# The maximum of d over partitions by TensorE and VectorE instead of GpSimd's partition_all_reduce, in a two-layer graph-attention kernel

## The chip, the cores and the metric

The kernel runs on one core of a Trainium2 chip. The metric is the device time of one execution in microseconds. The engines are TensorE (PE in the profile, with its weight loads as PEld), VectorE (DVE), ScalarE (ACT), GpSimd (POOL) and SyncE (SP, which here only issues DMAs). Each has an instruction queue of its own and works in order; they meet at semaphores.

## The reference, cut to what matters

The input is 32 graphs of 256 nodes with 384 features, and an adjacency matrix for each. Two residual layers follow one another. Layer 0 is masked softmax attention with 6 heads behind a layer norm. Layer 1 is the one that changes:

```python
h = jnp.einsum('bnd,ade->bane', feat_in, W)          # 12 heads of 32
th = jnp.tanh(h)
attn_src = jnp.einsum('bane,aeo->bano', th, w_src)   # s, one number a node and head
attn_dst = jnp.einsum('bane,aeo->bano', th, w_dst)   # d
attn = attn_src + jnp.swapaxes(attn_dst, 2, 3)       # s_i + d_j
attn = jnp.where(attn >= 0, attn, LEAKY_ALPHA * attn)
attn = jnp.where(~adj[:, None, :, :], -999.0, attn)
attn = jax.nn.softmax(attn, axis=-1)
feat_out = jnp.einsum('banm,bame->bane', attn, h) + b
# then elu, a sigmoid gate against feat_in, and the residual sum
```

The kernel needs, for each graph and head, the largest d over the 256 nodes. It keeps the exponentials in range with it. Nodes lie on partitions, two tiles of 128 to a graph, so this maximum runs over partitions.

## The kernel before, in words

The 32 graphs are worked in 16 pairs. Four tiles of 128 nodes (`T`) make a pair. The kernel is a software pipeline over pairs: in one round it runs layer 0 of pair p0, the first part of layer 1 of the pair before (p1), the rest of layer 1 of the pair before that (p2), and loads for the next one. Each engine has one body function, and the order of work in it is written out by hand: first 10 slots (the projections of layer 0, beside the rest of layer 1), then 15 steps. In each two steps layer 0 goes through one head of a graph pair: scores on TensorE (L411), row maxima on VectorE (L704), exponentials on ScalarE (L871), normalisation (L712, L715, L860), transposes on TensorE (L425), their copies on ScalarE (L892) and the context product (L442).

Layer 1 is spread over the same steps. In steps 0 and 1 TensorE projects h, in steps 2 to 5 the gate (the matmuls of L338 to L340, one tile in a step, added by VectorE in L720). ScalarE makes tanh, GpSimd multiplies by w_src and w_dst (L1020, L1021), VectorE sums to s and d (L723). Then:

- step 3 (`PREPARE`), VectorE: L726 takes the larger d of a graph's two tiles, 128 partitions x 24 columns (`dmax2`); L730 to L734 follow. GpSimd waits for it and runs `partition_all_reduce` (L998), which leaves the maximum in every partition (`dmax`).
- step 4, VectorE: L738 to L744 wait for `dmax` and make the arguments of the exponentials. ScalarE takes them (L895 to L897).
- steps 5, 7, 9, 11 (`FACTORS`), one tile each: VectorE (L753 to L756) and GpSimd (L1011) fill the two halves of `G`; ScalarE copies it to bf16 (L907); VectorE subtracts (L766); ScalarE (L901) and GpSimd (L1003) make the two remainders in `X`. These queues are in order, so what stands behind L907 on ScalarE, layer 0's next exponentials too, waits with it.
- step 7: TensorE transposes the parts of s (L517); from step 9 on it spreads them to rows (L358), VectorE compares them (L583) and TensorE gathers (L389).

PSUM has 8 banks. `_banks` deals banks 5, 6 and 7 in turn to the uses of layer 1 up to the transposed s; later 5 holds the spread rows, and 6 and 7 the sums. A use of a bank waits for the reader of the use before it. The lines around the old reduction are

```python
            if p1 is not None and s == PREPARE:                       # GpSimd, L995
                pool.wait_ge(dm_done.sem, dm_done.upto(p1, 1))
                settle(pool)
                nc.gpsimd.partition_all_reduce(dmax[:, :], dmax2[:, :], P, ...).then_inc(dmax_done.sem, 1)
            ...
            if p1 is not None and s == PREPARE + 1:                   # VectorE, L735
                dve.wait_ge(dmax_done.sem, dmax_done.upto(p1, 1))
```

Of the kernel before, what the change touches and what calls it, by code (L numbers as in the profile page):

```python
# [49 lines left out]
SD_STEPS = (1, 1, 2, 3)  # L50
PREPARE = 3
S_STEP = 7
FACTORS = (5, 7, 9, 11)
# [64 lines left out]
def _banks():  # L118
# [9 lines left out]
    layer1 = []  # L128
    for s in range(STEPS):
        layer1 += [("h", t) for t in at(H_STEPS, s)] + [("gate", t) for t in at(GATE_STEPS, s)]  # L130
    layer1 += [("sT", 0)]
    layer1 = [(x, 5 + n % 3) for n, x in enumerate(layer1)]
# [18 lines left out]
def graph_layers(nc, x, adj, adjT, Wq, Wk, Wv, Wf, W1, HwT, bq, bk, bv, bf, gb, w_src, w_dst, Hb, out):  # L151
# [42 lines left out]
    sd = sb("sd", [P, T, 2 * AH])  # L194
    dmax2, dmax = sb("dmax2", [P, 2 * AH]), sb("dmax", [P, 2 * AH])
    s_rest = sb("s_rest", [P, T, AH])
# [28 lines left out]
    def sig(name, per):  # L225
        return Signal(nc, name, per)
# [20 lines left out]
    th_done, h1_done, gl_done, gate_done = sig("th_done", T), sig("h1_done", T), sig("gl_done", T), sig("gate_done", T)  # L247
    tw_done, sd_done, dm_done, dmax_done = sig("tw_done", T), sig("sd_done", T), sig("dm_done", 1), sig("dmax_done", 1)
    parts_done, sT_done = sig("parts_done", 1), sig("sT_done", 1)
# [18 lines left out]
    def read(name, k):  # L268
        return {
            "A": (lo_done, k + 1), "Q": (q_done, k + 1), "K": (k_done, k + 1), "V": (v_done, k + 1),  # L270
            "S": (exp_done, 2 * k + 2), "PT": (pt_done, k + 1), "D": (y_done, k + 1),
            "E": (lo2_done, k + 1), "h": (h1_done, k + 1), "gate": (gl_done, k + 1), "sT": (sT_done, 1),
            "SR": (m_done, k + 1), "acc": (acc_out, 2 * T),
        }[name]
# [75 lines left out]
    def tensor_body(pe, p0, p1, p2):  # L350
# [143 lines left out]
        for s in range(STEPS):  # L494
            if p0 is not None and s % 2 == 0 and s // 2 < HEADS2:
                scores(s // 2)
            for what, name, t in [("h", "W1", t) for t in at(H_STEPS, s)] + [("gate", "Hw", t) for t in at(GATE_STEPS, s)]:
                if p1 is not None:
                    if used_before(p1, what, t):
                        pe.wait_ge(*reader_done(p1, what, t))  # L500
                    for c in range(KC):
# [3 lines left out]
                        last = project(bank_of(what, t), name, t, c)  # L505
                    last.then_inc(use1.sem, 1)
            if p0 is not None and s % 2 == 0 and 0 < s // 2 <= HEADS2:
                probs_T(s - 2)
                probs_T(s - 1)
# [48 lines left out]
    def vector_body(dve, pn, p0, p1, p2):  # L558
# [3 lines left out]
        d4 = d_of.rearrange(by_graph, c=2)  # L562
        D4 = dmax[:, :].rearrange("p (g h) -> p g h", g=2).unsqueeze(2).broadcast_to([P, 2, 2, AH])
        if pn is not None:
# [132 lines left out]
        for s in range(STEPS):  # L697
# [10 lines left out]
            if p0 is not None and s % 2 == 1 and s < UNITS:  # L708
# [5 lines left out]
                for n in (s - 1, s):  # L714
                    nc.vector.tensor_scalar(probs[:, n % 4, 1, :], probs[:, n % 4, 1, :], rinv[:, n % 4, 1:2], None,  # L715
                                            ALU.mult).then_inc(pn1_done.sem, 1)
            for t in at(GATE_STEPS, s) if p1 is not None else ():
                dve.wait_ge(use1.sem, use1.upto(p1, filled("gate", t)))
                o = bank_of("gate", t)
                nc.vector.tensor_tensor(gl[:, t, :], o[:, 0:H], Hb_b[:, :], ALU.add).then_inc(gl_done.sem, 1)  # L720
# [3 lines left out]
            if p1 is not None and s == PREPARE:  # L724
                dve.wait_ge(sd_done.sem, sd_done.upto(p1, T))
                nc.vector.tensor_tensor(dmax2[:, :].rearrange("p (g h) -> p g h", g=2), d4[:, :, 0, :],  # L726
                                        d4[:, :, 1, :], ALU.max).then_inc(dm_done.sem, 1)
# [7 lines left out]
            if p1 is not None and s == PREPARE + 1:  # L735

                dve.wait_ge(dmax_done.sem, dmax_done.upto(p1, 1))
                chain_d1.link(dve, nc.vector.tensor_tensor(u_sb[:, :, :].rearrange(by_graph, c=2),  # L738
# [190 lines left out]
    def gpsimd_body(pool, pn, p0, p1, p2):  # L929
# [57 lines left out]
        for s in range(STEPS):  # L987
            if p1 is not None and s == HY_STEP:
# [4 lines left out]
                for t in range(T):  # L993
                    nc.gpsimd.tensor_tensor(hy[:, t, :], hr[:, t, :], y[:, t, :], ALU.add).then_inc(hy_done.sem, 1)  # L994
            if p1 is not None and s == PREPARE:  # L995
                pool.wait_ge(dm_done.sem, dm_done.upto(p1, 1))
                settle(pool)
                nc.gpsimd.partition_all_reduce(dmax[:, :], dmax2[:, :], P, bass.bass_isa.ReduceOp.max).then_inc(dmax_done.sem, 1)  # L998
            if p1 is not None and s - MIDDLE in FACTORS:
# [31 lines left out]
    with block:  # L1031
# [66 lines left out]
        def _(pool):  # L1098
# [4 lines left out]
            nc.gpsimd.memset(sT[:, :], 0.0).then_inc(set_up, 1)  # L1103
            pool.wait_ge(set_up, 4)
            nc.gpsimd.affine_select(out=ident[:, :], in_=ident[:, :], compare_op=ALU.not_equal, fill=1.0, base=0,
                                    pattern=[[-1, P]], channel_multiplier=1).then_inc(set_up, 1)
            pool.wait_ge(set_up, 5)
            nc.gpsimd.tensor_copy(ident_b[:, :], ident[:, :]).then_inc(set_up, 1)
            pool.wait_ge(set_up, 6)
            pool.nop().then_inc(consts.sem, 1)  # L1110
            gpsimd_body(pool, 0, None, None, None)
            for j in range(3):
                nc.gpsimd.affine_select(out=sel[:, :, :], in_=sel[:, :, :], compare_op=ALU.not_equal, fill=1.0,
                                        base=-AH * j, pattern=[[-1, AH], [0, P]], channel_multiplier=1).then_inc(set_up, 1)
                pool.wait_ge(set_up, 7 + j)
            pool.wait_ge(rows_in.sem, 16 * 8)
# [39 lines left out]
```

## Time and profile before

| | |
|---|---|
| median of 3 runs | 1846.22 us (1845.89 to 1853.79) |
| the profiled execution | 1841.43 us, its span 1839.6 us |
| busy of the span | PE 77%, PEld 61%, DVE 67%, ACT 50%, POOL 39% |
| mean granted TensorE clock | 0.89 of full speed |

The span runs from the first to the last instruction. A busy share is an average over a pair's stages, which differ much; no engine is full. In the rows, a number in square brackets behind an instruction is how long its engine stood idle before it, with the instruction that released it; "issue" stands there where the profile shows no releaser.

### The profile page before, as it was taken

Reading aid. Unit: us, or ns where it says so; the run is one execution under the profiler, and the core shown is the slowest. Engines: PE = TensorE matmul, PEld = TensorE weight load, DVE = VectorE, ACT = ScalarE, POOL = GpSimd, SP = SyncE. Lnnn points to the kernel's source line nnn. Section 1 sums busy time; section 2 is a strip of 40 time slices with the busy share of each in tenths; the row PEclk is TensorE's granted clock in tenths of the full one; section 3 lists DMA queues with packets and bytes.
Section 4 is the critical chain, followed back from the end, with each engine's and each line's share of the span. In section 5 each row is a group of like instructions: output and inputs, shape, how many; then the busy total and the mean of one; then the engine's idle time right before and its main releaser. Section 6 shows DMA issues by size and latency. Waiting matters only on the chain.

```text
span 1839.6 us, 34873 instructions
## 1 busy us (share of the span) xinstructions
PE 1407.6 (77%) x11824; PEld 1120.1 (61%) x11872; DVE 1226.3 (67%) x3016; ACT 914.0 (50%) x2183; POOL 724.4 (39%) x813
## 2 busy tenths in 40 slices
PE   5696878779696796878779687886969779596644
PEld 4484746657485674746657475764847557374544
DVE  3356757668675675757668675776767677676747
ACT  3555363645536365463645636355563636536231
POOL 4033434435243353524335343343524335343434
PEclk9897989979798997989989898898989889898866
DMA  4000100001000010100001000010100001000000
GB/s 138 1 24 1 39 4 12 30 1 40 0 29 11 0 40 0 40 0 20 20 0 40 0 29 11 0 40 0 40 0 20 20 0 40 0 20 1 1 18 18
DMA packets 37644, 34.27 MB, mean 19 GB/s; under 512 B 18400, under 2 KB 37600, under 8 KB 37600
## 3 DMA queue, kind: packets, MB, share of 16 engines
q1 hardware_dynamic: 37600, 33.71, 5.9%
q8 instruction: 24, 0.39, 0.1%
q14 instruction: 20, 0.16, 0.0%
HBM read 21.12 MB, written 12.58 MB: 18 GB/s over the span
## 4 chain that ended last, share of the span: by engine, by line
issue 49%; POOL 22%; PE 12%; DVE 9%; ACT 5%; POOLq 1%; DMA 1%; SPq 0%; ACTq 0%; DVEq 0%
DVE Mp L583 3%; POOL part L939 3%; POOL X L1003 2%; POOL G L1011 2%; POOL hy L994 2%; POOL h L968 2%; PE bank L338 2%; POOL xb L974 2%; PE bank L339 2%; ACT probs L871 2%; PE bank L340 2%; POOL h L945 2%; POOL G L1021 2%; POOL G L1020 1%; PE bank L442 1%
## 5 line engine op out<-in xcount | busy, mean ns | idle before, releaser
L583 DVE SCALAR_TENSOR_TENSOR Mp<-bank,d_neg,adj_n 128x256 bf16<-128x256 f32 x768 | 317.3, 476 | 38.8 <-PE bank L358 38.6
L442 PE MATMUL bank<-probsT,v_sb 128*64 128x256 f32 x768 | 140.0, 499 | 188.0 <-ACT probsT L892 188.0
L871 ACT ACTIVATE probs<-bank,nmax 128x256 f32<-128x256 f32 x384 | 176.7, 473 | 120.9 <-DVE nmax L704 120.6
L1003 POOL TENSOR_TENSOR X<-G,X 128x792 bf16<-128x792 f32 x64 | 109.3, 1708 | 303.2 <-ACT X L901 303.2
L704 DVE TENSOR_REDUCE nmax<-bank 128x2 f32<-128x512 f32 x192 | 123.4, 685 | 123.0 <-PE bank L411 122.9
L442 PEld LDWEIGHTS bank<-probsT,v_sb 128*64 128x64 f32 x768 | 57.9, 169 | 237.2 <-ACT probsT L892 204.0
L389 PEld LDWEIGHTS bank<-X,Mp 128*128 128x128 bf16 x4608 | 181.0, 105 | 30.5 <-issue 16.0
L389 PE MATMUL bank<-X,Mp 128*128 128x66 bf16 x4608 | 194.8, 204 | 4.4 <-DVE Mp L583 4.4
L358 PE MATMUL bank<-sT,sel 128*128 128x256 bf16 x384 | 79.6, 291 | 144.8 <-DVE Mp L583 125.3
L939 POOL TENSOR_TENSOR part<-part 128x198 f32<-128x198 f32 x128 | 75.8, 613 | 214.1 <-DVE part L604 214.1
L907 ACT ACTIVATE X<-G 128x792 bf16<-128x792 f32 x64 | 55.2, 863 | 173.2 <-POOL G L1011 173.2
L358 PEld LDWEIGHTS bank<-sT,sel 128*128 128x128 bf16 x384 | 25.9, 100 | 162.6 <-DVE Mp L583 142.0
L411 PE MATMUL bank<-kT,qT 64*128 64x256 f32 x768 | 124.8, 449 | 0.0
L806 ACT ACTIVATE hT_hi<-bank 128x512 fp32r<-128x512 f32 x48 | 25.9, 596 | 192.9 <-PE bank L458 192.8
L602 DVE TENSOR_TENSOR part<-bank,a_neg 128x198 f32<-128x198 f32 x128 | 45.7, 357 | 110.2 <-PE bank L389 110.1
L425 PE MATMUL bank<-ident,probs 128*128 128x128 f32 x768 | 105.4, 281 | 16.8 <-ACT probs L860 16.8
L945 POOL TENSOR_TENSOR h<-h,gb_b 128x384 f32<-128x384 f32 x64 | 70.0, 1113 | 115.7 <-DVE h L616 115.7
L411 PEld LDWEIGHTS bank<-kT,qT 64*128 64x128 f32 x768 | 75.8, 214 | 58.9 <-issue 52.2
L425 PEld LDWEIGHTS bank<-ident,probs 128*128 128x128 f32 x768 | 87.0, 144 | 40.5 <-issue 18.9
L641 DVE SCALAR_TENSOR_TENSOR hT_lo<-bank,bv_c,hT_hi 128x512 fp32r<-128x512 f32 x48 | 35.9, 748 | 110.3 <-ACT hT_hi L800 110.3
L835 ACT ACTIVATE qT<-bank,bq_c 128x512 f32<-128x512 f32 x48 | 33.0, 688 | 151.6 <-PE bank L340 151.6
L892 ACT ACTIVATE probsT<-bank 128x512 f32<-128x512 f32 x192 | 104.9, 610 | 2.3 <-PE bank L425 2.3
(142 smaller groups left out, 4047.0 us busy)
## 6 DMA issues: line engine op xcount, KB each, us to landing
x_sb<-in_x SPq DMA_DIRECT2D x16, 768.0 KB, 4.7
out<-hy SPq DMA_DIRECT2D x32, 384.0 KB, 2.4
adj_u<-in_adj SPq DMA_DIRECT2D x16, 128.0 KB, 4.5
adjT_u<-in_adjT SPq DMA_DIRECT2D x16, 128.0 KB, 2.5
y<-in_Wq SPq DMA_DIRECT2D x1, 576.0 KB, 5.9
hr<-in_Wk SPq DMA_DIRECT2D x1, 576.0 KB, 9.4
hy<-in_Wv SPq DMA_DIRECT2D x1, 576.0 KB, 9.4
gl<-in_Wf SPq DMA_DIRECT2D x1, 576.0 KB, 10.3
```

Source lines behind the costliest of these rows:

```text
L358: last = nc.tensor.matmul(o[:, k * NODES:(k + 1) * NODES], sel[:, head + k, :], sT[:, g * NODES:(g + 1) * NODES], start=True, stop=True)
L389: last = nc.tensor.matmul(o, Mp[:, n % 2, k, j, seg(i)], X[:, 2 * g + j, part, :, head + k, :], start=False, stop=False, skip_group_check= ...
L411: last = nc.tensor.matmul(o[side][:, q * NODES:(q + 1) * NODES], qT[rows, c, seg(2 * g + q)], kT[rows, c, g * NODES:(g + 1) * NODES], star ...
L425: last = nc.tensor.transpose(o[:, k * NODES + q * P:k * NODES + (q + 1) * P], probs[:, n % 4, q, seg(k)], ident[:, :])
L442: last = nc.tensor.matmul(ctx[side * HD:(side + 1) * HD, g * NODES:(g + 1) * NODES], v_sb[:, 2 * g + k, head * HD:(head + 1) * HD], probsT ...
L583: last = nc.vector.scalar_tensor_tensor(Mp[:, n % 2, k, j, :], o[:, k * NODES:(k + 1) * NODES], d_neg[:, t, head + k:head + k + 1], adj_n[ ...
L704: nc.vector.tensor_reduce(nmax[:, n % 4, :], o[:, :].rearrange("p (q k) -> p q k", q=2), AX.X, ALU.max, negate=True).then_inc(max_done.sem, 1)
L871: nc.scalar.activation(probs[:, n % 4, q, :], o[:, q * NODES:(q + 1) * NODES], ACT.Exp, bias=nmax[:, n % 4, q:q + 1], accum_out=rsum[:, n ...
L892: nc.scalar.activation(probsT[:, n % 4, :, :].rearrange("p k q -> p (k q)"), o[:, :], ACT.Copy).then_inc(pt_done.sem, 1)
L939: nc.gpsimd.tensor_tensor(part1[:, i, :, :].rearrange(flat), part1[:, i, :, :].rearrange(flat), part2[:, i, :, :].rearrange(flat), ALU.add ...
L945: nc.gpsimd.tensor_tensor(h1[:, t, :, :], h1[:, t, :, :], gb_b[:, :].unsqueeze(1).broadcast_to([P, AH, OD]), ALU.add).then_inc(v1_done.sem, 1)
L1003: nc.gpsimd.tensor_tensor(X[:, t, 2, :, :, :].rearrange(f3), G[:, t % 2, :, :, :].rearrange(f3), X[:, t, 1, :, :, :].rearrange(f3), ALU.su ...
```

## The change

The reduction over partitions leaves GpSimd. `dmax2` becomes 128 x 128, zero outside its first 24 columns. In step 4 (`TOP_STEP`) TensorE transposes it into PSUM ("dT"), behind the scores and ahead of that step's gate product. VectorE takes the maximum of each row, 128 numbers (`top_c`, column h of d now on partition h), and multiplies the first 24 columns of the identity by it, row by row (`top_diag`). TensorE, behind the gate product, multiplies by a matrix of ones ("top"): every partition then has the 24 maxima, in PSUM, and L738 and L744 read them there. The two uses join the dealing of banks: dT takes 5, top takes 7, the third gate tile goes from 5 to 6, the fourth from 6 to 5, and the transposed s from 7 to 6. Two memsets are added to GpSimd's set-up.

```diff
 def _banks():
     for s in range(STEPS):
+        layer1 += [("dT", 0)] * (s == TOP_STEP)
         layer1 += [("h", t) for t in at(H_STEPS, s)] + [("gate", t) for t in at(GATE_STEPS, s)]
+        layer1 += [("top", 0)] * (s == TOP_STEP)
...
 tensor_body, step s, behind scores(s // 2)
+            if p1 is not None and s == TOP_STEP:
+                if used_before(p1, "dT", 0):
+                    pe.wait_ge(*reader_done(p1, "dT", 0))
+                pe.wait_ge(dm_done.sem, dm_done.upto(p1, 1))
+                nc.tensor.transpose(bank_of("dT", 0)[:, 0:P], dmax2[:, :], ident[:, :]).then_inc(use1.sem, 1)
             (h and gate products of this step)
+            if p1 is not None and s == TOP_STEP:
+                if used_before(p1, "top", 0):
+                    pe.wait_ge(*reader_done(p1, "top", 0))
+                pe.wait_ge(diag_done.sem, diag_done.upto(p1, 1))
+                nc.tensor.matmul(bank_of("top", 0)[:, 0:2 * AH], ones[:, :], top_diag[:, :],
+                                 start=True, stop=True).then_inc(use1.sem, 1)
...
 vector_body, step s, behind the row maxima of layer 0 and ahead of the gate's sum
+            if p1 is not None and s == TOP_STEP:
+                dve.wait_ge(use1.sem, use1.upto(p1, filled("dT", 0)))
+                chain_d1.link(dve, nc.vector.tensor_reduce(top_c[:, :], bank_of("dT", 0)[:, 0:P], AX.X, ALU.max), p1)
+                nc.vector.tensor_scalar(top_diag[:, :], ident[:, 0:2 * AH], top_c[:, 0:1], None,
+                                        ALU.mult).then_inc(diag_done.sem, 1)
...
-                dve.wait_ge(dmax_done.sem, dmax_done.upto(p1, 1))
+                dve.wait_ge(use1.sem, use1.upto(p1, filled("top", 0)))
...
 gpsimd_body
-            if p1 is not None and s == PREPARE:
-                pool.wait_ge(dm_done.sem, dm_done.upto(p1, 1))
-                settle(pool)
-                nc.gpsimd.partition_all_reduce(dmax[:, :], dmax2[:, :], P, bass.bass_isa.ReduceOp.max).then_inc(dmax_done.sem, 1)
...
+            nc.gpsimd.memset(dmax2[:, :], 0.0).then_inc(set_up, 1)
+            nc.gpsimd.memset(ones[:, :], 1.0).then_inc(set_up, 1)
```

## Rows read from the trace of the kernel before

**Rows 1.** List of waits: engine, line, releaser, us in total, times, longest.
```profile
POOL dmax L998 <- issue: 131.4, 16, 8.6
POOL G L1011 <- issue: 112.2, 16, 7.5
DVE u_sb L738 <- POOL dmax L998: 48.3, 16, 5.1
POOL mask L956 <- issue: 39.6, 1, 39.6
PEld bank L358 <- DVE Mp L583: 142.0, 91, 3.0
```
**Rows 2.** L998 and L1011 by line, 890 to 940 us: ns min/median/max, first and last start.
```profile
L998 POOLq MODIFY_POOL_CONFIG  x2: 11/11/11, 900.0 to 900.0; - x2
L1011 POOLq MODIFY_POOL_CONFIG  x2: 100/100/100, 906.0 to 906.0; - x2
```
**Rows 3.** Timeline of a middle pair, steps 3 to 6: start us, us, engine, line.
```profile
899.40 0.18 DVE L726 TENSOR_TENSOR dmax<-sd 128x24 f32<-128x24 f32 x1
...
899.76 1.14 PE L411 MATMUL bank<-kT,qT 64*128 64x256 f32 x8
...
900.92 1.29 DVE L704 TENSOR_REDUCE nmax<-bank 128x2 f32<-128x512 f32 x2 [0.44 <-PE bank L411]
...
902.32 0.34 PE L340 MATMUL bank<-Hw_hi,hT_lo 128*128 128x384 f32 x1
...
902.70 0.56 DVE L720 TENSOR_TENSOR gl<-bank,Hb_b 128x384 f32<-128x384 f32 x1 [0.49 <-PE bank L340]
...
904.79 0.34 PE L340 MATMUL bank<-Hw_hi,hT_lo 128*128 128x384 f32 x1
...
905.61 0.43 POOL L998 PARTITION_ALL_REDUCE dmax<-dmax  x1 [8.17 <-issue]
...
906.07 0.21 DVE L738 TENSOR_TENSOR u_sb<-sd,dmax 128x48 f32<-128x48 f32 x1 [2.81 <-POOL dmax L998]
...
906.61 1.13 PE L411 MATMUL bank<-kT,qT 64*128 64x256 f32 x8
...
907.45 0.32 ACT L897 ACTIVATE e_leak<-e_in,shift_c 128x48 f32<-128x48 f32 x1
907.66 0.55 DVE L720 TENSOR_TENSOR gl<-bank,Hb_b 128x384 f32<-128x384 f32 x1
...
908.63 1.09 PE L425 MATMUL bank<-ident,probs 128*128 128x128 f32 x8 [0.89 <-ACT probs L860]
...
908.76 0.17 DVE L756 COPY G<-e_leak 128x12 f32<-128x12 f32 x1
...
913.09 0.82 POOL L1011 TENSOR_TENSOR G<-h,e_leak 128x384 f32<-128x384 f32 x1 [7.05 <-issue]
914.00 0.86 ACT L907 ACTIVATE X<-G 128x792 bf16<-128x792 f32 x1 [5.02 <-POOL G L1011]
...
915.75 0.46 ACT L871 ACTIVATE probs<-bank,nmax 128x256 f32<-128x256 f32 x1
```
**Rows 4.** Timeline of the same pair, steps 6 to 8.
```profile
917.55 1.10 ACT L892 ACTIVATE probsT<-bank 128x512 f32<-128x512 f32 x2
...
918.51 0.90 ACT L901 ACTIVATE X<-G 128x792 bf16<-128x792 f32 x1
...
918.71 1.98 PE L442 MATMUL bank<-probsT,v_sb 128*64 128x256 f32 x8 [8.65 <-ACT probsT L892]
...
924.42 0.47 ACT L871 ACTIVATE probs<-bank,nmax 128x256 f32<-128x256 f32 x1 [1.02 <-DVE nmax L704]
```
**Rows 5.** Stretches: window, us, busy of each engine (instructions), granted clock, DMA, GB/s.
```profile
914.00:918.00 4.00, 0.00 (x0) 0.00 (x0) 1.89 (x4) 4.00 (x12) 0.00 (x0) 0.50 0.00 0
```
**Rows 6.** Timeline of the last pair, which has no layer 0 beside it.
```profile
1764.61 0.18 DVE L726 TENSOR_TENSOR dmax<-sd 128x24 f32<-128x24 f32 x1
...
1779.12 0.86 ACT L907 ACTIVATE X<-G 128x792 bf16<-128x792 f32 x1 [5.71 <-POOL G L1011]
```

More of the change, by code:

```diff
@@ L51 @@
 PREPARE = 3
+TOP_STEP = PREPARE + 1
 S_STEP = 7
@@ L194, in graph_layers @@
     sd = sb("sd", [P, T, 2 * AH])
-    dmax2, dmax = sb("dmax2", [P, 2 * AH]), sb("dmax", [P, 2 * AH])
+    dmax2, top_c, top_diag, ones = sb("dmax2", [P, P]), sb("top_c", [P, 1]), sb("top_diag", [P, 2 * AH]), sb("ones", [P, P])
     s_rest = sb("s_rest", [P, T, AH])
@@ L247, in graph_layers @@
     th_done, h1_done, gl_done, gate_done = sig("th_done", T), sig("h1_done", T), sig("gl_done", T), sig("gate_done", T)
-    tw_done, sd_done, dm_done, dmax_done = sig("tw_done", T), sig("sd_done", T), sig("dm_done", 1), sig("dmax_done", 1)
+    tw_done, sd_done, dm_done, diag_done = sig("tw_done", T), sig("sd_done", T), sig("dm_done", 1), sig("diag_done", 1)
     parts_done, sT_done = sig("parts_done", 1), sig("sT_done", 1)
@@ L272, in read @@
             "E": (lo2_done, k + 1), "h": (h1_done, k + 1), "gate": (gl_done, k + 1), "sT": (sT_done, 1),
+            "dT": (diag_done, 1), "top": (ein_done, 1),
             "SR": (m_done, k + 1), "acc": (acc_out, 2 * T),
@@ L562, in vector_body @@
         d4 = d_of.rearrange(by_graph, c=2)
-        D4 = dmax[:, :].rearrange("p (g h) -> p g h", g=2).unsqueeze(2).broadcast_to([P, 2, 2, AH])
+        D4 = bank_of("top", 0)[:, 0:2 * AH].rearrange("p (g h) -> p g h", g=2).unsqueeze(2).broadcast_to([P, 2, 2, AH])
         if pn is not None:
@@ L725, in vector_body @@
                 dve.wait_ge(sd_done.sem, sd_done.upto(p1, T))
-                nc.vector.tensor_tensor(dmax2[:, :].rearrange("p (g h) -> p g h", g=2), d4[:, :, 0, :],
+                nc.vector.tensor_tensor(dmax2[:, 0:2 * AH].rearrange("p (g h) -> p g h", g=2), d4[:, :, 0, :],
                                         d4[:, :, 1, :], ALU.max).then_inc(dm_done.sem, 1)
@@ L1103, in _ @@
             nc.gpsimd.memset(sT[:, :], 0.0).then_inc(set_up, 1)
-            pool.wait_ge(set_up, 4)
+            nc.gpsimd.memset(dmax2[:, :], 0.0).then_inc(set_up, 1)
+            nc.gpsimd.memset(ones[:, :], 1.0).then_inc(set_up, 1)
+            pool.wait_ge(set_up, 6)
             nc.gpsimd.affine_select(out=ident[:, :], in_=ident[:, :], compare_op=ALU.not_equal, fill=1.0, base=0,
                                     pattern=[[-1, P]], channel_multiplier=1).then_inc(set_up, 1)
-            pool.wait_ge(set_up, 5)
+            pool.wait_ge(set_up, 7)
             nc.gpsimd.tensor_copy(ident_b[:, :], ident[:, :]).then_inc(set_up, 1)
-            pool.wait_ge(set_up, 6)
+            pool.wait_ge(set_up, 8)
             pool.nop().then_inc(consts.sem, 1)
@@ L1114, in _ @@
                                         base=-AH * j, pattern=[[-1, AH], [0, P]], channel_multiplier=1).then_inc(set_up, 1)
-                pool.wait_ge(set_up, 7 + j)
+                pool.wait_ge(set_up, 9 + j)
             pool.wait_ge(rows_in.sem, 16 * 8)
```

## The prediction, made before the result was known

> **What bounds the kernel now.** I read the shares of the page first: no engine is full, so the time is in waits between engines, and the question is which of them stop the whole machine. The list of waits comes next. The reader sees there two holes on GpSimd with no releaser, 131.4 us ahead of the reduction and 112.2 us ahead of L1011, both exactly 16 times, once a pair, and VectorE's 48.3 us for the reduction [rows 1]. Then I took L998 and L1011 by line: beside each stands a pair of pool-configuration instructions, at 900.0 ahead of the reduction and at 906.0 behind it [rows 2]. The timeline of one middle pair shows what they do. VectorE has `dmax2` at 899.58 (899.40 + 0.18), GpSimd is configured at 900.0 and the reduction, 0.43 us long, starts at 905.61: 5.6 us of nothing. Behind it, GpSimd is configured at 906.0, ScalarE has finished the last exponential that L1011 needs at 907.77, and L1011 starts only at 913.09, 7.0 us after the configuration and 5.3 us after its data [rows 2, 3]. I read both holes as the exchange of GpSimd's code for the reduction and back.
>
> What they cost differs. Through the first hole TensorE has work: gate product, transposes, context, scores, almost without a gap from 899.76 to 907.74, and only VectorE stands still, for 2.81 us. Through the second everything stops: ScalarE waits 5.02 us at L907, and layer 0's exponentials and the copies of its transposes are queued behind it, so TensorE has nothing from 910.06 (918.71 - 8.65) to 918.71 [rows 3, 4]. This wait ends last in the stage, and it is the one that counts.
>
> **The change part by part**, in the same pair, with the clock of the trace.
>
> *The transpose on TensorE.* The scores end at 900.90 (899.76 + 1.14), 1.3 us after `dmax2`, so TensorE doesn't wait for it. Eight transposes of this shape take 1.09 us, 0.14 each; I add 0.14 to TensorE's queue [rows 3]. Its ends are nothing, if it slips into the queue's gaps, and 0.5, if it runs alone and none of its fill is hidden (some four of these steps).
>
> *Two instructions on VectorE.* The two row maxima of layer 0 end at 902.21, long after the transpose. The row maximum over 128 numbers has no row of its own: over 512 it is 0.645 (half of 1.29), the smallest VectorE instruction is 0.17. Nearest by its size is a quarter of the columns, between the two; I take 0.3. The product with the identity, 24 columns, is the 0.17 of L756. `top_diag` is there at 902.7, at the latest 903.1 [rows 3].
>
> *The product with ones.* TensorE gets to it when the gate product ends, 902.66 + 0.14 = 902.80, so it waits for nothing or for 0.3. Its own price lies between nothing and one transpose with its hand-over; I take 0.3 for wait and product together, and TensorE's queue is then 0.45 late from here on. The hand-over to VectorE is short: the gate product ends at 902.66 and L720 starts at 902.70 [rows 3].
>
> *VectorE's step 4.* The gate's sum takes 902.84 to 903.40, while top arrives at about 903.1. L738 starts at 903.45 instead of 906.07. Reading the maxima from PSUM may add some hundredths to L738 and L744.
>
> *ScalarE and GpSimd.* From L738 to the end of L897 it is 1.70 us now (907.77 - 906.07), so 905.15; ScalarE has the copies of two transposes ahead, which TensorE delivers 0.45 later, so I write 905.6. With no reduction there is no exchange of code: L1011 runs from 905.7 to 906.5. VectorE's half of G ends at 908.93 now, 1.27 after the start of the gate's sum at 907.66. That sum now follows the fourth gate tile, 905.13 + 0.45 = 905.6, and so the half of G ends at 906.9. L907 starts at 907.2 instead of 914.00, 6.8 us earlier [rows 3].
>
> *What is late next.* Layer 0's scores end at 907.74 + 0.45 = 908.2; the first row maximum is there at 908.85, the second at 909.5. ScalarE gets to the exponentials 1.75 after L907 starts (915.75 - 914.00), at 908.95. Both come together: the four take 1.8 (915.75 to 917.55), the copies 0.96, so L901 starts at 911.8 instead of 918.51 [rows 3, 4]. I write 6.6 us for a middle pair. From there on every engine stands as before, only earlier; the loads of x are far ahead and can't hold it. What is late next is layer 0's own chain from scores to exponentials, no longer GpSimd.
>
> *The last pair* has no layer 0. From L726 to L907 it is 14.5 us there and 14.6 in the middle pair [rows 3, 6]. With the new way the middle pair has 7.8 (899.40 to 907.2), 1.29 of it row maxima of layer 0 that the last pair lacks; so 6.5 there, and 8 us are won.
>
> *Banks and set-up.* The third gate tile, the fourth and the transposed s change banks; the reader of each bank's use before is done by then (for the fourth gate tile it is `top_diag`, for which TensorE has already waited at the product with ones), so I cost this at nothing. The two memsets stand in a set-up behind which GpSimd is idle for 39.6 us once [rows 1]; each is a third of L1011's columns, 0.82 us at most, and uncovered they would cost under 2 us in all.
>
> *Sum.* 15 x 6.6 + 8 = 107 us. The profiled execution took 1841.43, so 1734.4; the median of the runs is 4.8 above that execution, so the forecast is 1739.
>
> A rule stands against the second term. The Trainium skill, GPSIMD Engine Reference, section 2.1 Instruction dispatch, prices the first call to a freshly loaded kernel at about 6 us behind the configuration, with no instruction to see. By it the first hole is such a load (5.6 us here, and 16 times, not once). To the letter it speaks of the call to the newly loaded code, the reduction, and not of the plain tensor_tensor behind it; the sum without the second hole is the first rival.
>
> **The rivals.**
>
> *The second hole is not the reduction's.* GpSimd would then be slow to wake behind e_leak for a reason of its own, 5.3 us. L1011 would start at 905.6 + 5.3 = 910.9 instead of 913.09: 2.2 us a pair, in the last pair 4 at most, 37 in all, 1809 from the median. For it: no releaser is shown. Against it: 16 holes in 64 executions of L1011, each behind a reduction, and the configuration beside it [rows 1, 2].
>
> *The clock.* In the stretch in which TensorE stands still the granted clock is 0.50, the lower level of 1.2 GHz, and the context product behind it takes 1.98 us [rows 4, 5]. With the idle time cut from 8.65 to about 2 us the clock may stay at 2.4 GHz. What that gives is bounded by ScalarE's next wait for a row maximum, 1.02 us [rows 4]: 15 us more, 1724. Against it: 2 us of idleness are left, and I don't count on it.
>
> *Part of it is given back.* Only the stretch in which all engines stand still, 910.06 to 913.09, would stay won; what is earlier by more would meet a later wait of the same pair. 15 x 3.0 + 8 = 53, 1793. For it: ScalarE, VectorE and TensorE hand layer 0 around in a ring, and one late link is enough. Against it: nothing in the pair runs on a clock of its own.
>
> *Slower.* The new way has three hand-overs between TensorE and VectorE, on in-order queues that layer 0 needs. If each costs h, L738 starts at about 901.04 + 0.6 + 3h. L907 follows 2.8 later, and it is later than before from L738 at 911.2, so from h = 3.2 us. The longest of 91 waits of a weight load for VectorE is 3.0 [rows 1], and the bare hand-over above is 0.04. At h = 4 a pair loses 2.4 us: 15 x 2.4 = 36, 1882. The Trainium skill's GPSIMD Engine Reference, section 4.1 Engine selection, gives a reduction along partitions to GpSimd and would put the advantage on the old side; no run here has yet shown the other way.
>
> **How the numbers follow.** Forecast 0.64, the clock 0.17, given back 0.08, the second hole stays 0.06, slower 0.05. From 1716 to 1770 the forecast, with its unknown instructions (0.5 us a pair either way, and 2 us a pair for what I mis-order), and the clock's case are held; left out are the other three, 0.19. About 0.5%, 9 us, is what a measurement of this kernel can tell from no change. Faster holds the first four, 0.95; I halve the last between slower, 0.03, and same, 0.02.
>
> **What would show it.** Right: no configuration instruction on GpSimd, L1011's first tile within 0.2 us of L897's end, no "issue" wait there; L738's wait under 1 us; L907's first wait under 1 us; the context product's idle time near 2 us; a pair every 101.5 us instead of 108.2 (865.2 us from L726 of the middle pair to that of the last, 8 pairs on [rows 3, 6]). Wrong: a hole ahead of L1011 that stays near 5 us (the second hole is not the reduction's), or TensorE idle in step 4 ahead of the gate product or ahead of the product with ones (the hand-overs cost).

## The result, and the profile after

The changed kernel takes 1724.6 us, median of 4 runs (1721.18 to 1727.15). The kernel before took 1847.49 beside it (4 runs, 1845.89 to 1853.79). The ratio is 0.9328, with an interval from 0.9298 to 0.9357: 123 us faster, where 107 were forecast. The forecast of 1739.0 is 14.4 us too high, and the time lies inside the range from 1716 to 1770.

The profiled execution of the changed kernel took 1727.15 us, its span 1725.2, at a mean granted clock of 0.938 (1841.43, 1839.6 and 0.890 before). On its page TensorE, VectorE and ScalarE have larger shares of a shorter span, and 9 stands in nearly every slice of the granted clock:

```profile
span 1725.2 us, 34951 instructions
...
PE 1373.5 (80%) x11872; PEld 1099.6 (64%) x11920; DVE 1233.7 (72%) x3048; ACT 915.2 (53%) x2183; POOL 716.8 (42%) x799
...
PEclk9799999989999998999999999999999999999966
```

The list of waits answers to [rows 1] (engine, line, releaser, us in total, times, longest). Lines have moved: L1027 is the old L1011, L927 the old L907, L917 the old L897, L776 the old L756.

```profile
POOL G L1027 <- ACT e_leak L917: 128.9, 16, 8.4
...
ACT X L927 <- POOL G L1027: 92.6, 48, 2.6
...
ACT X L927 <- DVE G L776: 7.5, 16, 1.6
```

GpSimd's half of G still has 128.9 us of idle time ahead of it, but now with a releaser: ScalarE's last exponential. Both "issue" holes are gone, and so are the configuration instructions of [rows 2]. GpSimd is idle because its data are not there yet. Of ScalarE's wait ahead of the first tile of G, 5.02 us in [rows 3], there remain 7.5 us in all 16 pairs, 0.47 each, and VectorE ends them.

The timeline of the middle pair that answers to [rows 3, 4], and two lines of the last pair [rows 6]. L746 is the old L726, L758 the old L738, L921 the old L901, L446 the old L442. To lay the pair over that of before, add 47.65 us (`dmax2`: 851.75 and 899.40).

```profile
851.75 0.18 DVE L746 TENSOR_TENSOR dmax<-sd 128x24 f32<-128x24 f32 x1
...
853.17 0.33 PE L505 MATMUL bank<-ident,dmax 128*128 128x128 f32 x1
...
854.48 0.28 DVE L734 TENSOR_REDUCE top_c<-bank 128x1 f32<-128x128 f32 x1
...
854.79 0.24 DVE L735 TENSOR_SCALAR top_diag<-ident,top_c 128x24 f32<-128x24 f32 x1
...
855.18 0.37 PE L520 MATMUL bank<-top_diag,ones 128*128 128x24 f32 x2
...
855.59 0.20 DVE L758 TENSOR_TENSOR u_sb<-sd,bank 128x48 f32<-128x48 f32 x1
...
857.52 0.33 ACT L917 ACTIVATE e_leak<-e_in,shift_c 128x48 f32<-128x48 f32 x1
...
857.93 0.83 POOL L1027 TENSOR_TENSOR G<-h,e_leak 128x384 f32<-128x384 f32 x1 [8.17 <-ACT e_leak L917]
...
859.47 0.86 ACT L927 ACTIVATE X<-G 128x792 bf16<-128x792 f32 x1 [0.39 <-DVE G L776]
...
861.41 0.48 ACT L891 ACTIVATE probs<-bank,nmax 128x256 f32<-128x256 f32 x1
...
864.19 0.89 ACT L921 ACTIVATE X<-G 128x792 bf16<-128x792 f32 x1
...
864.38 1.97 PE L446 MATMUL bank<-probsT,v_sb 128*64 128x256 f32 x8 [2.37 <-ACT probsT L912]
...
869.20 0.48 ACT L891 ACTIVATE probs<-bank,nmax 128x256 f32<-128x256 f32 x1
...
872.17 1.08 PE L446 MATMUL bank<-probsT,v_sb 128*64 128x256 f32 x8 [2.49 <-ACT probsT L912]
...
1657.86 0.18 DVE L746 TENSOR_TENSOR dmax<-sd 128x24 f32<-128x24 f32 x1
...
1664.79 0.86 ACT L927 ACTIVATE X<-G 128x792 bf16<-128x792 f32 x1 [1.56 <-DVE G L776]
```

The maximum is ready at 855.55 (855.18 + 0.37), and VectorE uses it 0.04 us later, without a wait. GpSimd starts 0.08 us behind `e_leak` (857.52 + 0.33 = 857.85). L921 then stands 6.67 us earlier in its pair than before (918.51 - 864.19 - 47.65), and layer 0's next exponentials 7.57 us earlier (924.42 - 869.20 - 47.65). The extra 0.90 lies between those two. The granted clock in that stretch shows what differs there. First after (window, us, busy of PE, PEld, DVE, ACT, POOL with instructions, granted clock, DMA share, GB/s), in this pair from ahead of the context product of step 7 to behind that of step 9:

```profile
863.00:864.00 1.00, 0.00 (x0) 0.00 (x0) 0.96 (x4) 1.00 (x4) 0.00 (x0) 0.99 0.00 0
864.00:867.00 3.00, 2.29 (x9) 0.90 (x10) 0.89 (x4) 1.88 (x4) 1.84 (x2) 0.50 0.00 0
868.00:873.00 5.00, 2.51 (x24) 1.54 (x20) 3.97 (x11) 4.87 (x14) 0.06 (x1) 1.00 0.00 0
```

Then the same view of before, which goes on from [rows 5]:

```profile
918.00:924.00 6.00, 4.96 (x20) 2.50 (x22) 1.48 (x6) 3.54 (x7) 2.47 (x2) 0.51 0.00 0
924.00:926.00 2.00, 1.00 (x10) 0.70 (x7) 1.87 (x3) 1.58 (x7) 0.00 (x0) 1.00 0.00 0
```

Before, TensorE stood still for 8.65 us and then worked six more at the lower level (1.2 GHz). After, it stands still for 2.37 us in this pair, the clock still falls, and by 868 it is back at 2.4 GHz. The context product of step 7 is as slow as before (1.97 us), that of step 9 takes 1.08. The scores between the two, first before, then after, hold the extra 0.90: they start 6.68 us earlier (921.58 - 867.25 - 47.65) and are 0.89 shorter.

```profile
921.58 2.08 PE L411 MATMUL bank<-kT,qT 64*128 64x256 f32 x8
```

```profile
867.25 1.19 PE L415 MATMUL bank<-kT,qT 64*128 64x256 f32 x8
```

The middle pair is one of five here. In the other ten of the 15 pairs that have layer 0 beside them, the clock does not fall behind the same idle time, and the context product of step 7 takes 1.08; before, it took 1.97 or 1.98 in all 15. The next pair of the changed kernel shows it:

```profile
967.30 1.08 PE L446 MATMUL bank<-probsT,v_sb 128*64 128x256 f32 x8 [2.38 <-ACT probsT L912]
```

```profile
965.00:970.00 5.00, 2.54 (x18) 1.37 (x20) 2.77 (x8) 3.80 (x11) 1.92 (x2) 1.00 0.00 0
```

### The profile page after: what moved, and what is told of

It is laid out like the page before. It is cut to its first block, busy times and chain, and to the rows that moved or that the text cites. A ratio compares the mean times of both kernels' runs of the same rounds, so it can differ in the third digit from the quotient of the medians.

```text
span 1725.2 us, 34951 instructions
## 1 busy us (share of the span) xinstructions
PE 1373.5 (80%) x11872; PEld 1099.6 (64%) x11920; DVE 1233.7 (72%) x3048; ACT 915.2 (53%) x2183; POOL 716.8 (42%) x799
## 4 chain that ended last, share of the span: by engine, by line
issue 44%; POOL 24%; PE 17%; DVE 8%; ACT 6%; POOLq 1%; DMA 1%; SPq 0%; ACTq 0%; DVEq 0%
DVE Mp L598 3%; PE bank L342 3%; POOL X L1019 3%; PE bank L344 3%; PE bank L343 3%; POOL part L959 3%; POOL G L1027 3%; POOL hy L1014 2%; POOL h L988 2%; POOL xb L994 2%; POOL h L965 2%; ACT probs L891 2%; PE bank L446 2%; PE bank L415 2%; POOL G L1037 2%
## 5 line engine op out<-in xcount | busy, mean ns | idle before, releaser
L446 PE MATMUL bank<-probsT,v_sb 128*64 128x256 f32 x768 | 124.6, 453 | 95.0 <-ACT probsT L912 95.0
L393 PEld LDWEIGHTS bank<-X,Mp 128*128 128x128 bf16 x4608 | 170.6, 102 | 30.1 <-issue 15.8
L393 PE MATMUL bank<-X,Mp 128*128 128x66 bf16 x4608 | 184.8, 200 | 4.4 <-DVE Mp L598 4.4
L446 PEld LDWEIGHTS bank<-probsT,v_sb 128*64 128x64 f32 x768 | 53.0, 155 | 139.4 <-ACT probsT L912 111.4
L415 PE MATMUL bank<-kT,qT 64*128 64x256 f32 x768 | 119.9, 434 | 0.0
L927 ACT ACTIVATE X<-G 128x792 bf16<-128x792 f32 x64 | 55.4, 865 | 100.1 <-POOL G L1027 92.6
L1027 POOL TENSOR_TENSOR G<-h,e_leak 128x384 f32<-128x384 f32 x64 | 53.2, 832 | 128.9 <-ACT e_leak L917 128.9
L988 POOL TENSOR_TENSOR h<-h,hr 128x384 f32<-128x384 f32 x64 | 70.9, 1127 | 86.2 <-DVE h L638 86.2
L415 PEld LDWEIGHTS bank<-kT,qT 64*128 64x128 f32 x768 | 72.1, 203 | 52.6 <-issue 46.8
```

Of the source, the lines that this page charges most:

```text
L393: last = nc.tensor.matmul(o, Mp[:, n % 2, k, j, seg(i)], X[:, 2 * g + j, part, :, head + k, :], start=False, stop=False, skip_group_check= ...
L415: last = nc.tensor.matmul(o[side][:, q * NODES:(q + 1) * NODES], qT[rows, c, seg(2 * g + q)], kT[rows, c, g * NODES:(g + 1) * NODES], star ...
L446: last = nc.tensor.matmul(ctx[side * HD:(side + 1) * HD, g * NODES:(g + 1) * NODES], v_sb[:, 2 * g + k, head * HD:(head + 1) * HD], probsT ...
L988: nc.gpsimd.tensor_tensor(v, v, hr[:, t, :], ALU.subtract).then_inc(w1_done.sem, 1)
L1027: nc.gpsimd.tensor_tensor(G[:, t % 2, 1, :, 0:OD], h1[:, t, :, :], e_leak[:, t, :].unsqueeze(2).broadcast_to([P, AH, OD]), ALU.mult).then_ ...
```

## The experiments

Each ratio is to the kernel before, run on the same chip in the same group: 1841.78 us beside the first four, 1845.4 beside the next four, 1849.2 beside the last two. My theory: a reduction on GpSimd takes that engine away for some 13 us, because its code is exchanged on the way in and on the way back, and the way back holds up the whole machine. The main rivals: VectorE's wait for the result was the price; or the hole ahead of L1011 has nothing to do with the reduction.

**The reduction put back, its result unused.** The new route stays, and so no engine needs `dmax`.

```diff
+            if p1 is not None and s == PREPARE:                       # gpsimd_body
+                pool.wait_ge(dm_done.sem, dm_done.upto(p1, 1))
+                settle(pool)
+                nc.gpsimd.partition_all_reduce(dmax[:, :], dmax2[:, 0:2 * AH], P, ...).then_inc(dmax_done.sem, 1)
```

> The kernel after, with GpSimd's partition_all_reduce still run in step 3 at its old place; nothing reads its result. Theory (the reduction exchanges GpSimd's code, and the way back stops the pair at L1011): the first tile of G waits on GpSimd until some 13.7 us after dmax2 as before, so nearly the whole gain goes, 1830 to 1848 us, although VectorE no longer waits for the reduction. Rival (GpSimd is slow to wake for the first tile of G for a reason of its own, and the gain came by the way over TensorE): 1720 to 1735 us.

Measured: 1841.2 us, ratio 1.0002 (0.998 to 1.0025). The whole gain is gone. Its waits and the timeline of a middle pair:

```profile
POOL dmax L1022 <- issue: 131.6, 16, 8.9
...
POOL G L1035 <- issue: 110.1, 16, 7.7
```

```profile
896.24 0.18 DVE L750 TENSOR_TENSOR dmax<-sd 128x24 f32<-128x24 f32 x1
...
900.08 0.20 DVE L762 TENSOR_TENSOR u_sb<-sd,bank 128x48 f32<-128x48 f32 x1
...
902.01 0.33 ACT L921 ACTIVATE e_leak<-e_in,shift_c 128x48 f32<-128x48 f32 x1
...
902.42 0.43 POOL L1022 PARTITION_ALL_REDUCE dmax<-dmax  x1 [8.14 <-issue]
...
909.50 0.82 POOL L1035 TENSOR_TENSOR G<-h,e_leak 128x384 f32<-128x384 f32 x1 [6.65 <-issue]
...
910.41 0.86 ACT L931 ACTIVATE X<-G 128x792 bf16<-128x792 f32 x1 [6.86 <-POOL G L1035]
```

VectorE's wait is gone: L762 runs 3.84 us behind `dmax2`, where before it took 6.67 [rows 3]. That is worth nothing, since GpSimd is back only 13.26 us behind `dmax2` (909.50 - 896.24; 13.69 in [rows 3]), 7.16 after `e_leak`. ScalarE simply waits 6.86 us at L931 instead of 5.02. VectorE's wait was not the price as long as the second hole stood.

**Only the instruction behind the second hole moved.** In the kernel before, GpSimd's half of the first tile of G goes to VectorE; the reduction stays where it is.

```diff
+                if t == 0:                                            # vector_body, behind L753
+                    nc.vector.tensor_tensor(G[:, 0, 1, :, 0:OD], h1[:, 0, :, :],
+                                            e_leak[:, 0, :].unsqueeze(2).broadcast_to([P, AH, OD]), ALU.mult).then_inc(g2_done.sem, 1)
-            if p1 is not None and s in FACTORS:                       # gpsimd_body
+            if p1 is not None and s in FACTORS[1:]:
```

> The kernel before, with the second half of G of the pair's first tile multiplied on VectorE instead of GpSimd (L1011, tile 0 alone). The reduction and VectorE's wait for it stay; only what waited behind the second hole is freed. Theory (the second hole carries most): L907 about 4.4 us earlier a pair, 1777 us, 1760 to 1785. Rival (VectorE's wait for the reduction is the larger part): 1815 to 1840 us. If the hole only moves to the next GpSimd instruction and stops the pair there: 1840 or more.

Measured: 1768.89 us, ratio 0.960 (0.9561 to 0.9639), 73 us faster. The timeline of a middle pair:

```profile
870.34 0.18 DVE L726 TENSOR_TENSOR dmax<-sd 128x24 f32<-128x24 f32 x1
...
876.98 0.21 DVE L738 TENSOR_TENSOR u_sb<-sd,dmax 128x48 f32<-128x48 f32 x1 [2.77 <-POOL dmax L1001]
...
880.35 0.86 ACT L910 ACTIVATE X<-G 128x792 bf16<-128x792 f32 x1 [0.45 <-DVE G L759]
```

L910 stands 10.01 us behind `dmax2`, where L907 stood 14.60 behind it [rows 3]. VectorE's wait of 2.77 us is still there, and now it is on the path. A pair, from the first `dmax2` to the last by 15, takes 104.2 us here, 108.9 before and 101.4 after. So taking the second hole off the path is worth 4.7 us a pair, with 0.55 us more work on VectorE in it. The rest of the change is worth another 2.8. Of that, 2.2 are there at L904, which answers to L901: it stands 14.66 us behind `dmax2` here, L921 after 12.42 (means of 15 pairs). This fits VectorE's wait of 2.77 less the cost of the new route. The remaining 0.5 comes behind that place, where the granted clock differs: the context product of step 7 is slow (1.97 or 1.98) in all 15 pairs here, and in five after.

**TensorE kept busy in the stall, in the kernel before.** To see what the low clock costs by itself:

```diff
+                if p0 is not None:                                    # tensor_body, step 7, behind L517
+                    for _ in range(60):
+                        nc.tensor.transpose(bank[5][:, 384:512], ident[:, :], ident[:, :])
```

> The kernel before, with 60 transposes of the identity added on TensorE in step 7 of each pair that has layer 0 beside it, into columns that nothing reads, so that TensorE is at work through most of the 8.65 us in which it stood idle. The stall on GpSimd stays. Theory (part of the gain beyond the forecast is the clock that no longer falls in the stall): 0.7 to 1.5 us a pair, 1822 to 1837 us, and the context product behind the stall at 1.1 us instead of 1.98. Rival (the clock is worth nothing here, as ScalarE's queue hides it): 1843 to 1850 us.

Measured: 1833.53 us, ratio 0.9961 (0.9941 to 0.9981), 8 us faster. The timeline, whose `dmax2` starts at 898.61:

```profile
909.38 6.77 PE L521 MATMUL bank<-ident 128*128 128x128 f32 x60
...
912.19 0.82 POOL L1014 TENSOR_TENSOR G<-h,e_leak 128x384 f32<-128x384 f32 x1 [6.77 <-issue]
...
917.82 1.08 PE L442 MATMUL bank<-probsT,v_sb 128*64 128x256 f32 x8 [1.67 <-ACT probsT L895]
...
922.40 0.46 ACT L874 ACTIVATE probs<-bank,nmax 128x256 f32<-128x256 f32 x1
...
925.32 1.98 PE L442 MATMUL bank<-probsT,v_sb 128*64 128x256 f32 x8 [2.37 <-ACT probsT L895]
```

The hole is as long as ever, but the granted clock is 1.00 from 907 to 924, the context product takes 1.08 instead of 1.98 (in all 15 pairs), and the next exponentials stand 23.79 us behind `dmax2` instead of 25.02 [rows 4]: 1.2 won there. The clock then falls at the next idle stretch (925.32, 1.98), so about half of it is kept, 0.55 us a pair (8 over 15), a little under my 0.7 to 1.5.

**The new kernel without the reduction over partitions.** Its four instructions are left out, and every partition uses its own `dmax2` in place of the maximum.

```diff
-        D4 = bank_of("top", 0)[:, 0:2 * AH].rearrange("p (g h) -> p g h", g=2).unsqueeze(2).broadcast_to([P, 2, 2, AH])
+        D4 = dmax2[:, 0:2 * AH].rearrange("p (g h) -> p g h", g=2).unsqueeze(2).broadcast_to([P, 2, 2, AH])
...
-                dve.wait_ge(use1.sem, use1.upto(p1, filled("top", 0)))
+                dve.wait_ge(dm_done.sem, dm_done.upto(p1, 1))
```

> The kernel after, with the maximum over partitions left out: each partition uses its own maximum of the two tiles, so the transpose, the row maximum, the product with the identity and the product with ones are gone. It tells what the new way still costs. Theory (0.45 us of TensorE's queue a pair, nothing else): 1717 us, 1712 to 1721. Rival (all of it is hidden): 1722 to 1727. Rival (the chain of the four instructions is on the path in full, about 1.5 us a pair): 1695 to 1705.

Measured: 1712.79 us, ratio 0.9318 (0.9286 to 0.935). Its interval holds the changed kernel's ratio (0.9328 in the first comparison, 0.935 in the one below), so its time can't say what the route costs. Its trace gives a figure: L921 stands 11.86 us behind `dmax2` there and 12.42 in the changed kernel (means of 15 pairs), 0.56 later with the route. The next run asks the same by time.

**Each new instruction twice**, and the changed kernel once more beside it. The second row maximum and the second product with the identity wait for the first pair.

```diff
+                nc.tensor.transpose(bank_of("dT", 0)[:, 0:P], dmax2[:, :], ident[:, :])
...
+                nc.tensor.matmul(bank_of("top", 0)[:, 0:2 * AH], ones[:, :], top_diag[:, :], start=True, stop=True)
...
+                chain_d1.link(dve, nc.vector.tensor_scalar(top_diag[:, :], ident[:, 0:2 * AH], top_c[:, 0:1], None, ALU.mult), p1)
+                chain_d1.link(dve, nc.vector.tensor_reduce(top_c[:, :], bank_of("dT", 0)[:, 0:P], AX.X, ALU.max), p1)
```

> The kernel after, with each of the four new instructions done twice (transpose, row maximum, product with the identity, product with ones). Theory (TensorE's queue and VectorE's chain of step 4 are on the path with what they add, about 0.5 us a pair): 1732 us, 1728 to 1736. Rival (hidden): 1722 to 1727. Rival (each hand-over counts in full): 1745 or more.

> The kernel after, unchanged, beside the other three on one chip, as their measure: 1724 us, or the ratio 0.933 to the kernel before. No theory expects another time.

Measured: 1733.9 us doubled, ratio 0.9393 (0.9376 to 0.9409); 1725.16 unchanged, ratio 0.935 (0.9335 to 0.9366). The difference of 8.7 us is 0.54 a pair (over 16), as expected. So the new route is on the path, and one more of it costs less than half of the 1.22 us that its four instructions take in the timeline (0.33 + 0.28 + 0.24 + 0.37).

**TensorE kept busy in the changed kernel**, with 14 transposes of the identity in step 7 and 14 in step 9.

```diff
+                if p0 is not None:                                    # step 7; the same in step 9
+                    for _ in range(14):
+                        nc.tensor.transpose(bank[7][:, 384:512], ident[:, :], ident[:, :])
```

> The kernel after, with 14 transposes of the identity in TensorE's idle stretch of step 7 and 14 in that of step 9, into columns that nothing reads. Theory (the clock falls once in the first stretch, and most of it is hidden behind ScalarE's queue): 0.2 to 0.6 us a pair, 1714 to 1721 us. Rival (the clock still costs what the row of the context product shows, 0.9 us and more a pair): 1700 to 1712. Rival (the added work delays layer 0): 1726 or more.

Measured: 1720.22 us, ratio 0.9325 (0.9307 to 0.9343); mean granted clock 0.958 against 0.941 in the unchanged kernel beside it. It is 5 us faster, but the intervals just overlap (0.9335 and 0.9343): in the direction of the clock's share, and small. In the changed kernel nine of the 15 pairs have a slow context product in step 7 or 9 (five and four), here none has.

**GpSimd's order turned.** GpSimd makes its half of G for tile t + 1 ahead of the remainder of tile t.

```diff
             if p1 is not None and s in FACTORS:
                 t = FACTORS.index(s)
+                if t == 0:
+                    half_G(0)
+                if t < T - 1:
+                    half_G(t + 1)
...
 (the remainder of the tile before, L1019; then the old place of half_G)
-                nc.gpsimd.tensor_tensor(G[:, t % 2, 1, :, 0:OD], h1[:, t, :, :],
-                                        e_leak[:, t, :].unsqueeze(2).broadcast_to([P, AH, OD]), ALU.mult).then_inc(g2_done.sem, 1)
```

> The kernel after, with GpSimd's order in steps 5 to 11 turned: the second half of G of tile t+1 (L1027) ahead of the remainder of tile t (L1019) instead of behind it. With the reduction gone, ScalarE's copy L927 of tiles 1 to 3 waits some 1.9 us each for L1027, which stands behind a 1.7 us remainder. Theory (this queue is the next bound): 1 to 4 us a pair, 1660 to 1708 us. Rival (layer 0's chain from scores to exponentials takes its place at once): 1715 to 1727.

Measured: 1714.2 us, ratio 0.9289 (0.927 to 0.9308), 11 us better than the changed kernel, and short of what the theory gave (and 0.8 below the rival's 1715). The timeline shows what came late in place of GpSimd:

```profile
858.23 2.08 PE L415 MATMUL bank<-kT,qT 64*128 64x256 f32 x8
...
861.07 0.48 ACT L891 ACTIVATE probs<-bank,nmax 128x256 f32<-128x256 f32 x1 [1.77 <-DVE nmax L719]
...
869.01 0.48 ACT L891 ACTIVATE probs<-bank,nmax 128x256 f32<-128x256 f32 x1 [2.16 <-DVE nmax L719]
```

L927's waits for GpSimd are gone, but the scores take 2.08 us instead of 1.13 (in 11 of 15 pairs), and layer 0's exponentials wait for their row maxima. The low clock now ends last.

**Both together**: the turned order, and 18 and 14 transposes in steps 7 and 9, edits as in the two above.

> The kernel with GpSimd's order turned (e5_order), and 18 transposes of the identity in TensorE's idle stretch of step 7 and 14 in that of step 9, into columns that nothing reads. In e5_order ScalarE waits 1.77 and 2.16 us for row maxima behind matmuls at the lower clock, where in the kernel after GpSimd's queue hid them. Theory (the clock is the next bound there): 1 to 2 us a pair below e5_order, 1682 to 1700 us. Rival (TensorE's clock is no bound here either): 1708 to 1716.

Measured: 1683.13 us, ratio 0.9101 (0.9075 to 0.9127). This is the fastest of all the kernels, 2.5 points of the ratio below the changed kernel. The timeline and a stretch of the same pair:

```profile
838.72 2.18 PE L536 MATMUL bank<-ident 128*128 128x128 f32 x18
...
841.59 1.08 PE L446 MATMUL bank<-probsT,v_sb 128*64 128x256 f32 x8 [0.69 <-ACT probsT L918]
...
845.03 0.47 ACT L897 ACTIVATE probs<-bank,nmax 128x256 f32<-128x256 f32 x1 [0.74 <-DVE nmax L725]
```

```profile
838.52:842.52 4.00, 3.31 (x30) 2.52 (x28) 3.20 (x9) 4.00 (x13) 0.15 (x1) 1.00 0.00 0
```

The granted clock stays at 1.00 over the steps in which it fell before, and a pair takes 98.9 us. The transposes alone gave 5 us and the order alone 11; together they give 46 (0.935 - 0.9101 = 0.0249, of 1849.2). With the order alone the low clock ended last; with the transposes alone ScalarE's wait for GpSimd's half of G was still 92.8 us in 48 times, as in the changed kernel (92.6).

**A reduction early in the pair, of a constant.** In the changed kernel GpSimd reduces columns of the identity at the end of step 1; nothing waits for the result. If the way back were loaded when the next plain instruction is wanted, it would be as long as before; if it starts right behind the reduction, part of it should lie under work.

```diff
+            if p1 is not None and s == 1:                             # gpsimd_body
+                nc.gpsimd.partition_all_reduce(dmax[:, :], ident[:, 0:2 * AH], P, bass.bass_isa.ReduceOp.max)
```

> The kernel after, with a partition_all_reduce of a constant (24 columns of the identity; nothing reads its result) on GpSimd at the end of step 1, behind the last product with w_dst, some 2.3 us earlier than the old place and with nothing to wait for. Theory (each such reduction takes GpSimd away for some 13 us from the moment it is issued, whatever it waits for, and the pair pays what of this reaches past the exponentials): the first tile of G starts about 5 us later than in the kernel after instead of 7 to 8, 4.2 us a pair and a little for the clock, 1785 to 1800 us. Rival (the wait for dmax2 was part of the hole, and an early reduction is hidden): 1722 to 1735. Rival (the way back only begins when the next instruction for GpSimd is released, so its 5 to 7 us count in full): 1830 or more.

Measured: 1810.76 us, ratio 0.9775 (0.9738 to 0.9813), more than the 1785 to 1800 expected. First its configuration instructions by line, then its timeline, in a pair whose `dmax2` is at 891.92 and whose L1028 is the old L1011:

```profile
L1041 POOLq MODIFY_POOL_CONFIG  x2: 7/7/7, 890.1 to 890.2; - x2
...
L1028 POOLq MODIFY_POOL_CONFIG  x2: 100/100/100, 896.3 to 896.3; - x2
```

```profile
895.88 0.43 POOL L1041 PARTITION_ALL_REDUCE dmax<-ident  x1 [5.93 <-issue]
...
903.20 0.82 POOL L1028 TENSOR_TENSOR G<-h,e_leak 128x384 f32<-128x384 f32 x1 [6.89 <-issue]
```

Here the second configuration stands right behind the reduction, though L1028's data come at 898.02, 1.7 us later. From the first configuration to L1028 it is 13.1 us (890.1 to 903.20), as in [rows 2, 3] (900.0 to 913.09). L1028 stands 11.28 behind `dmax2`; in the changed kernel that is 6.18 (857.93 - 851.75). So it is 5.1 late, as the theory said, but a pair pays 5.5 (106.9 - 101.4), and I had priced 4.2. At the old L901 it is 4.5 late (mean of 15 pairs), and at layer 0's next exponentials 5.3: the context product of step 7 is slow again in all 15 pairs. The mechanism held; its price was short by what comes with the clock.

## Why the prediction came out as it did

*The two holes are the exchange of code.* That both belong to the reduction is shown. Without it both are gone in all 16 pairs; with an unused one both are back, 131.6 and 110.1 us; with an early one they move with it. The rival in which the second hole is not the reduction's (1809) falls. That the holes are filled with the loading of code is read from the configuration instructions at their start. No row shows the code itself: the DMA share is 0.00 from 899.90 to 905.60 and from 906.00 to 913.10 in the kernel before.

The way in takes 5.6 us in [rows 2, 3] (900.0 to 905.61) and 5.8 in the early reduction (890.1 to 895.88). The Trainium skill, GPSIMD Engine Reference, section 2.1 Instruction dispatch, prices the first call to a freshly loaded kernel at about 6 us, measured there as 5.95, and these rows agree with it on the way in. They show it at every reduction of the execution, and 6.9 to 7.1 us more between the second configuration and the plain instruction behind it (906.0 to 913.09, 896.3 to 903.20), without which the sum would have missed the larger part.

*The wait that counts is the second.* Right: taking the second away alone gave 73 us, taking VectorE's wait away alone gave nothing (1.0002). The prediction said nothing of what the first hole is worth after that; it is most of the other 2.8 us a pair.

*The new instructions.* The sum had L738 at 903.45 and it stands at 903.24 (855.59 + 47.65). The row maximum over 128, without a row of its own, was put at 0.3 and took 0.28. The product with the identity was put at 0.17 and took 0.24. The transpose waits for nothing, as forecast: it follows the scores. The product with ones starts 0.11 us behind the last gate matmul, which ends at 855.07, where 0 to 0.3 of wait was expected. TensorE's queue was put 0.45 late and is 0.54 late: its next transposes start at 855.39, and before at 902.50 (902.50 - 47.65 = 854.85). No hand-over costs anything near 3.2 us; the one to L758 is 0.04. The rival that forecast slower (1882) had the route right and the price wrong by far. Doubling the route costs 8.7 us in all.

The Trainium skill's GPSIMD Engine Reference, section 4.1 Engine selection, gives the reduction along partitions to GpSimd. For this shape, 128 x 24, the measurement goes the other way: the same kernel takes 1725 us without GpSimd's reduction and 1841 with it.

*The middle of the chain.* `e_leak` was forecast to end at 905.6 and ends at 905.5; L907 at 907.2 and it stands at 907.12; the exponentials at 908.95 and they stand at 909.06; L901 at 911.8 and it stands at 911.84. L901 is 6.67 us earlier, with 6.6 written down.

*"From there on every engine stands as before, only earlier."* This is the step that failed. It turned 6.6 us at L901 into 6.6 us a pair. From the first `dmax2` to the last, 15 intervals, it is 112.0 us less (1633.28 to 1521.26), 7.47 a pair. From the middle pair of [rows 3] to the last the forecast was one pair every 101.5 us, and it is 100.8 ((1657.86 - 851.75) / 8). So the term of 15 x 6.6 = 99 was in fact 112. By the trace of the repetition, whose pairs take 101.70, it was 108.

The missing 0.87 us a pair lies where the rival on the clock had put it. Its bound was 1.02 at ScalarE's next wait for a row maximum; there the gain grows from 6.67 to 7.57 us in the middle pair, and the wait of 1.02 is gone [rows 4]. The prediction didn't count on it, because 2 us of idleness were left. In ten of the 15 pairs the clock does stay up over them. In the other five it falls, but it comes back sooner: in the middle pair it is at the upper level by 868 instead of 924 - 47.65 = 876.35. I had not asked when it comes back.

This table has the same places in several of the kernels: mean us behind the pair's `dmax2`, over the 15 pairs with layer 0 beside them, and in how many of these the context product of step 7 is slow (over 1.9 us).

| kernel | L901 | next exponentials | between the two | next `dmax2` | slow in |
|---|---|---|---|---|---|
| before | 19.12 | 24.86 | 5.74 | 108.89 | 15 |
| changed, with the unused reduction | 18.99 | 24.43 | 5.44 | 108.51 | 15 |
| half of the first G on VectorE | 14.66 | 20.17 | 5.51 | 104.20 | 15 |
| early reduction of a constant | 16.90 | 22.63 | 5.73 | 106.88 | 15 |
| before, with 60 transposes | 19.04 | 23.83 | 4.79 | 108.08 | 0 |
| changed | 12.42 | 17.29 | 4.87 | 101.42 | 5 |
| changed, repeated | 12.42 | 17.26 | 4.84 | 101.70 | 4 |
| changed, with 14 and 14 transposes | 12.41 | 17.20 | 4.79 | 101.22 | 0 |

Wherever the clock falls in every pair, the exponentials come 5.4 to 5.7 us behind L901, with the hole on the path or off it. Where it falls in five pairs or fewer, they come 4.8 to 4.9 behind it, with the hole left in too. So up to the next exponentials the 0.87 (5.74 - 4.87) is shown to be the clock's. What a pair keeps of it to its end is less sure: in the kernel before, full clock in that stretch wins 1.0 there, 0.8 a pair by the trace (108.89 - 108.08) and 0.55 by the medians.

So the forecast had the cause of the two holes and the chain up to L901 right, with L901 itself within 0.1 us, and put the clock's part at nothing. Its range held the time because it was drawn to hold the rival on the clock too. That this rival's 1724 is met to 0.6 us is in part luck: the profiled execution of before lies 6.1 us below its median (1847.49 - 1841.43), that of after 2.6 above (1727.15 - 1724.6).

*The last pair.* 8 us were forecast; behind the last `dmax2` the execution is 7.65 shorter (75.0 to 67.3). From `dmax2` to L927 it is 6.93 (1664.79 - 1657.86) instead of 14.51 [rows 6], with 6.5 forecast: VectorE's half of G is late by 1.56, not GpSimd's.

*"Given back"* (1793) falls: no later wait of the pair took any of it back up to L921, and from there the gain grows.

*Set-up.* Nothing to be seen of the two memsets. The time up to the first `dmax2` is 136.6 us in this execution and 131.3 in that of before, but 130.1 in the repetition of the changed kernel; over all the profiled executions here it runs from 128.9 to 136.9. With these 5.3 us the two profiled executions differ by 114.3 us (112.0 + 7.65 - 5.3). The medians differ by 123, as each execution lies off its median by what is said above.

## What to carry to other kernels

A GpSimd library operation is to be read by its configuration instructions, not by its own record: this one shows 0.43 us and takes the engine away for 13. When two waits stand side by side, the worth of each depends on whether the other still stands, so taking one away and seeing nothing does not show that it is free. When a stall of TensorE gets shorter, look up whether the granted clock still falls and when it comes back, and price the stretch up to there as well. Look at every pair: the middle one stood here for five of 15.

## What was not expected of the hardware

The way back from the reduction is longer than the way in (6.9 to 7.1 us against 5.6 to 5.8) and begins by itself. [Rows 2, 3] show as much, with the configuration at 906.0 and the data at 907.77. In the early reduction the second configuration was at 896.3, right behind the reduction's end (895.88 + 0.43 = 896.31), while the instruction that it serves had its data later.

The same idle time of 2.37 to 2.38 us ahead of the context product brought the clock down in five of 15 pairs of one execution and not in the other ten (four and eleven in the repetition).

Identity transposes whose result nobody reads keep the granted clock up. Sixty took 6.77 us, 0.113 each, and the context product behind them took 1.08 instead of 1.98. In the changed kernel with the turned order, 32 of them a pair and the 2.4 GHz level bought 1714.2 to 1683.13 us, by the ratios 0.9289 and 0.9101.
